# State-space mixer and expert layer on one core: tiles of 4 states x 32 rows instead of 16 states x 8 heads

**Trace summary.** One profiled execution on the slowest core, in us unless ns is written; L12 is line 12 of the kernel. 1 busy time (PEld: TensorE's weight loads), 2 busy tenths in 40 slices (PEclk: granted clock), 3 DMA queues, 4 the chain that ended last, 5 costly groups with the idle time before them and its releaser, 6 DMA issues. The chain is left out here.

```text
span 669.0 us, 8684 instructions
## 1 busy us (share of the span) xinstructions
PE 544.7 (81%) x2448; PEld 275.4 (41%) x2448; DVE 537.5 (80%) x890; ACT 435.6 (65%) x867; POOL 438.7 (66%) x402
## 2 busy tenths in 40 slices
PE   4708562789998989988999799898999895898696
PEld 1203110334552555444543455344635453355364
DVE  4248799999989978999999978998899889884300
ACT  2424842497679856796789566976788575483254
POOL 0025575477878778678867866877877777586133
PEclk9957675799999979999999999998999797899699
DMA  7399999988998899789988997889988997750000
GB/s 217 115 292 394 327 309 393 323 265 293 392 358 278 286 391 344 232 278 370 391 298 278 345 397 262 278 294 380 338 263 288 363 389 245 234 195 0 17 1 16
DMA packets 110134, 186.15 MB, mean 278 GB/s; under 512 B 9902, under 2 KB 23366, under 8 KB 110086
## 3 DMA queue, kind: packets, MB, share of 16 engines
q1 hardware_dynamic: 110086, 185.60, 80.5%
HBM read 141.52 MB, written 44.04 MB: 277 GB/s over the span
## 5 line engine op out<-in xcount | busy, mean ns | idle before, releaser
L422 POOL TENSOR_TENSOR prod<-state,cmat 128x512 f32<-128x512 f32 x256 | 320.4, 1272 | 114.1 <-DVE state L850 105.0
L490 ACT ACTIVATE rows<-rows,neg_a 128x512 f32<-128x512 f32 x256 | 176.2, 719 | 46.3 <-DMA rows<-spread 46.2
L831 DVE TENSOR_TENSOR ps_dr<-rows,ps_ab 128x512 f32<-128x512 f32 x256 | 173.0, 676 | 25.4 <-DMA rows<-spread 20.2
L850 DVE TENSOR_TENSOR_SCAN state<-rows,carry,ps_dr 128x512 f32<-128x512 f32 x128 | 162.5, 1270 | 7.7 <-ACT rows L490 6.7
L850 DVE TENSOR_TENSOR_SCAN state<-rows,ps_dr 128x512 f32<-128x512 f32 x128 | 154.9, 1210 | 17.1 <-ACT rows L490 16.9
L743 PE MATMUL ps_c<-xn2T,w 128*128 128x512 f32 x224 | 126.0, 645 | 9.1 <-ACT hid L528 9.1
L762 PEld LDWEIGHTS ps_c<-w,hid 128*128 128x128 f32 x896 | 115.2, 199 | 31.4 <-issue 29.7
L762 PE MATMUL ps_c<-w,hid 128*128 128x128 f32 x896 | 126.6, 289 | 0.0
L528 ACT ACTIVATE hid<-ps_c,b 128x512 f32<-128x512 f32 x112 | 77.2, 689 | 60.1 <-PE ps_c L743 59.6
L469 POOL TENSOR_TENSOR acc<-scaled,acc 128x512 f32<-128x512 f32 x56 | 71.2, 1271 | 32.1 <-ACT scaled L538 31.5
L656 PE MATMUL ps_y<-prod,cst 128*32 128x512 f32 x512 | 73.0, 641 | 18.2 <-POOL prod L422 18.2
(11 more groups left out here) (135 smaller groups left out, 525.9 us busy)
## 6 DMA issues: line engine op xcount, KB each, us to landing
rows<-spread SPq DMA_DIRECT2D x512, 256.0 KB, 6.2
spread<-val SPq DMA_DIRECT2D x32, 1280.0 KB, 9.7
xt<-x_in SPq DMA_DIRECT2D x8, 256.0 KB, 5.1
xres<-x_in SPq DMA_DIRECT2D x8, 256.0 KB, 5.8
block_out<-acc SPq DMA_DIRECT2D x8, 256.0 KB, 5.5
w<-w_in SPq DMA_DIRECT2D x1, 1024.0 KB
cw_b<-conv_w_in SPq DMA_DIRECT2D x1, 512.0 KB, 5.4
cst<-consts_in SPq DMA_DIRECT2D x1, 226.0 KB, 2.7
```

The costliest lines, as they stand in the source:

```text
L422: pool.tensor_tensor(prod[:, n_mod(i), :], state[:, n_mod(i), :], cmat[:, par, :], ALU.mult).then_inc(s_pr, 1)
L490: act.activation(rows[:, 0, i % AHEAD, :], rows[:, 0, i % AHEAD, :], ACT.Exp, scale=neg_a[:, d:d + 1]).then_inc(s_de, 1)
L831: dve.tensor_tensor(ps_dr[i % DRB][:, :], rows[:, 1, i % AHEAD, :], ps_ab[par][:, :], ALU.mult).then_inc(s_dr, 1)
L850: dve.tensor_tensor_scan(state[:, n_mod(i), :], rows[:, 0, i % AHEAD, :], ps_dr[i % DRB][:, :], initial, ALU.mult, ALU.add).then_inc(s_h, 1)
```

**Timings so far.**

- median of 3 runs: 666.42 us
- profiled execution's own time: 670.83 us
- its span: 669.0 us
- busy PE / PEld / DVE / ACT / POOL: 544.7 / 275.4 / 537.5 / 435.6 / 438.7 us
- DMA: 186.15 MB, mean 278 GB/s
- first scan starts, last scan starts: 44.2 us, 608.0 us
- 140 to 220 us: busy DVE / POOL / ACT, DMA share: 76.15 / 62.15 / 64.84 us, 0.94
- 600 to 669 us: busy DVE: 15.4 us

**Computes.**

```
x = x + ssm(layernorm(x));  x = x + experts(layernorm(x))       # x: (4, 1024, 128), float32
# ssm, for each of 8 heads, 32 channels d, 16 states n
xin, z = split(xh @ W_in);  xc = silu(causal_conv4(xin));  dtr, B, C = split(xc @ W_xp)
dt = softplus(dtr @ W_dt + b_dt);  A = -exp(A_log)
h[d,n] = exp(dt[d] * A[d,n]) * h[d,n] + dt[d] * B[n] * xc[d]     # over time
y[d] = sum_n h[d,n] * C[n] + Dp[d] * xc[d];  out = (y * silu(z)) @ W_out
# experts: router, top 2 of 8, relu hidden layer of 256, weighted sum
```

**Modification.** A tile now has 4 states of 32 channel rows. The 4 tiles of a set (same channels, other states) share their dt and dt*x rows, which are loaded once per set from a single DRAM copy, each row read for four partitions. B and C are copied to SBUF, written to DRAM four times and loaded as four tiles each. The decay has buffers of its own, and the drive lies in SBUF. The three PSUM banks of the drive go to the expert layer, which now has two banks for hidden and two for outputs; the jobs of the projections alternate between two banks. The slot tables are new. At the start TensorE runs four products on a zeroed drive buffer.

```diff
+SETS = 6
+DEC = 6
+DRV = 3
+BEFORE = 4
@@ buffers
-        rows = sb("rows", [P, 2, AHEAD, TOK])
-        spread = nc.dram_tensor("spread", [2, 2, NT, COPIES, P, TOK], F32, kind="Internal").ap()
+        rows = sb("rows", [P, 2, SETS, TOK])
+        decay = sb("decay", [P, DEC, TOK])
+        drive = sb("drive", [P, DRV, TOK])
+        bc_own = sb("bc_own", [P, 2, TOK])
+        bc = sb("bc", [P, 2, NQ, TOK])
+        spread = nc.dram_tensor("spread", [2, 2, NT, P, TOK], F32, kind="Internal").ap()
+        bc_all = nc.dram_tensor("bc_all", [2, 2, NQ * H, NS, NS, TOK], F32, kind="Internal").ap()
@@ SyncE
+            def spread_bc(c, w, par):
...
+                for k in range(NS):
+                    sp.dma_start(bc_all[par, w, :, k, :, :], bc_own[:, w, :]).then_inc(s_bw[w], 16)
+            def fetch_set(c, T, R, par):
...
+                    source = spread[par, w, T, 32 * R:32 * R + 32, :].unsqueeze(1).to_broadcast([32, NS, TOK])
+                    sp.dma_start(rows[:, w, n % SETS, :], source).then_inc(s_ld[w][n % SETS], 16)
+            def fetch_bc(c, w, S, par):
...
+                source = bc_all[par, w, H * S:H * S + H, :, :, :].rearrange("h l m t -> (h l m) t")
+                sp.dma_start(bc[:, w, S, :], source).then_inc(s_bl[w][S], 16)
@@ GpSimd
-                pool.tensor_tensor(prod[:, n_mod(i), :], state[:, n_mod(i), :], cmat[:, par, :],
+                pool.tensor_tensor(prod[:, n_mod(i), :], state[:, n_mod(i), :], bc[:, 1, S, :],
@@ ScalarE
-                act.activation(rows[:, 0, i % AHEAD, :], rows[:, 0, i % AHEAD, :], ACT.Exp,
+                act.activation(decay[:, n % DEC, :], rows[:, 0, place, :], ACT.Exp,
@@ TensorE
+                pe.wait_ge(s_zero, 1)
+                for _ in range(BEFORE):
+                    pe.matmul(ps_r[:, :], drive[:, 0, 0:P], drive[:, 0, :], start=True, stop=True)
@@ VectorE
-                dve.tensor_tensor(ps_dr[i % DRB][:, :], rows[:, 1, i % AHEAD, :], ps_ab[par][:, :],
+                dve.tensor_tensor(drive[:, n % DRV, :], rows[:, 1, place, :], bc[:, 0, S, :],
                                   ALU.mult).then_inc(s_dr, 1)
-                dve.tensor_tensor_scan(state[:, n_mod(i), :], rows[:, 0, i % AHEAD, :], ps_dr[i % DRB][:, :],
+                dve.tensor_tensor_scan(state[:, n_mod(i), :], decay[:, n % DEC, :], drive[:, n % DRV, :],
                                        initial, ALU.mult, ALU.add).then_inc(s_h, 1)
```

More of the change, by code:

```diff
@@ L84 @@
[L84 to L94, removed]
+BEFORE = 4
+PE_AT = dict(turn=1, in0=4, in1=5, in2=5, in3=6, dtr=14, dt0=14, dt1=15, c=17, b=20, y=4, out=5, turn2=9,
+             route=13)
@@ new lines @@
+ACT_AT = dict(norm=0, xnT=1, cv0=4, cv1=8, silu=11, dtr=11, sp00=12, sp01=13, sp02=14, sp10=17, sp11=17,
+              sp12=18, c=18, b=21, norm2=10, turn2=11, expo=15)
+DVE_AT = dict(stat0=0, stat1=1, stat2=2, dt0=34, dt1=42, gate0=43, gate1=10, x2=15, cstat0=15, cstat1=16,
+              cstat2=16)
+POOL_AT = dict(rstd=0, mul0=17, mul1=20, rstd2=6)
+SP_AT = dict(xt=3, store=13, residual=10, spread00=14, spread10=17, spread01=26, spread11=20, bc0=25, bc1=16)
+SET0_AT = [20, 27, 31, 31]
+SET1_AT = [8, 9, 12, 12]
@@ new lines @@
+B_AT = [28, 33, 37, 40]
+C_AT = [30, 37, 43, 44]
+ROUTE_AT = [25, 26, 27, 28, 30, 31, 31, 32, 32, 33, 34, 35, 36, 36, 37, 38, 38]
+HIDDEN_AT = [13, 13, 17, 17, 17, 17, 18, 19, 22, 23, 23, 24, 28, 31, 31, 31]
+RELU_AT = [12, 12, 15, 15, 16, 18, 21, 23, 24, 26, 28, 30, 30, 30, 31, 31]
+EXPERT_AT = [16, 16, 17, 18, 19, 19, 23, 23, 28, 28, 31, 31, 32, 33, 33, 33]
+SCALE_AT = [19, 19, 23, 27, 30, 30, 35, 35]
+ADD_AT = [20, 25, 26, 28, 34, 34, 46, 47]
+HIDDEN_LAST = [12, 16, 16, 16, 17, 17, 18, 18, 18, 18, 18, 21, 28, 28, 30, 31]
@@ L96 @@
+RELU_LAST = [14, 14, 14, 14, 15, 15, 19, 19, 21, 23, 30, 32, 35, 38, 40, 40]
+EXPERT_LAST = [16, 17, 18, 18, 18, 18, 18, 18, 25, 25, 30, 31, 32, 39, 40, 40]
+SCALE_LAST = [19, 19, 20, 25, 32, 41, 44, 44]
+ADD_LAST = [18, 20, 21, 31, 31, 41, 48, 50]
 Y_AT = 6
 K_ID, K_YSEL = 0, 128
-K_HM1 = K_YSEL + NQ * 32
+K_HM1 = K_YSEL + 32
 K_HM2 = K_HM1 + H
@@ L105 @@
 K_HMX = K_HM3 + H
-K_TURN = K_HMX + H
-K_END = K_TURN + P
-COPIES = 5
+K_END = K_HMX + H
 C_CB = 0
@@ L241, in build @@
         s_xc = sem("xc_silu")
-        s_b = sem("b_ready")
-        s_c = sem("c_ready")
+        s_bc = [sem("b_ready"), sem("c_ready")]
+        s_bw = [sem("b_written"), sem("c_written")]
+        s_bl = [[sem(f"{name}_loaded_{S}") for S in range(NQ)] for name in ("b", "c")]
         s_spa = sem("softplus_act")
@@ L247, in build @@
         s_wr = [[sem(f"spread_{w}{T}") for T in range(NT)] for w in range(2)]
-        s_ld = [[sem(f"{name}_rows_{r}") for r in range(AHEAD)] for name in ("dt", "dx")]
+        s_ld = [[sem(f"{name}_rows_{r}") for r in range(SETS)] for name in ("dt", "dx")]
         s_de = sem("decay_ready")
@@ L313, in steps, with set_of @@
             step(None, None, None, n_chunks - 1, 0)
-        def fetched(c, i):
-            return 16 * (DI // AHEAD * c + i // AHEAD + 1)
+        def set_of(c, i):
+            T, S, R = tile_of(i)
+            n = 2 * NS * c + NS * T + R
+            return n % SETS, 16 * (n // SETS + 1)
         def nonneg(eng, s, value):
@@ L349, in spread_out @@
                     nonneg(sp, s_h, DI * (c - 1))
[L350 to L369, removed]
+                sp.dma_start(spread[par, w, T, :, :], val[:, w, T, :]).then_inc(s_wr[w][T], 16)
+            def spread_bc(c, w, par):
+                sp.wait_ge(s_bc[w], c + 1)
+                nonneg(sp, s_pr if w else s_dr, DI * (c - 1))
+                for k in range(NS):
+                    sp.dma_start(bc_all[par, w, :, k, :, :], bc_own[:, w, :]).then_inc(s_bw[w], 16)
+            def fetch_set(c, T, R, par):
+                n = 2 * NS * c + NS * T + R
+                old = n - SETS
+                for w, used in ((0, s_de), (1, s_dr)):
+                    sp.wait_ge(s_wr[w][T], 16 * (c + 1))
+                    if old >= 0:
+                        sp.wait_ge(used, DI * (old // (2 * NS)) + DT * (old % (2 * NS) // NS) + DT - NS + old % NS + 1)
+                    source = spread[par, w, T, 32 * R:32 * R + 32, :].unsqueeze(1).to_broadcast([32, NS, TOK])
+                    sp.dma_start(rows[:, w, n % SETS, :], source).then_inc(s_ld[w][n % SETS], 16)
+            def fetch_bc(c, w, S, par):
+                sp.wait_ge(s_bw[w], 16 * NS * (c + 1))
+                if c > 0:
+                    sp.wait_ge(s_pr if w else s_dr, DI * (c - 1) + DT + NS * S + NS)
+                source = bc_all[par, w, H * S:H * S + H, :, :, :].rearrange("h l m t -> (h l m) t")
+                sp.dma_start(bc[:, w, S, :], source).then_inc(s_bl[w][S], 16)
             def opening():
@@ L376, in opening @@
                     spread_out(0, w, 0, 0)
-                for i in range(AHEAD):
-                    fetch(0, i, 0)
+                spread_bc(0, 0, 0)
+                fetch_set(0, 0, 0, 0)
+                fetch_bc(0, 0, 0, 0)
+                for R in range(1, NS):
+                    fetch_set(0, 0, R, 0)
+                fetch_bc(0, 0, 1, 0)
+                spread_bc(0, 1, 0)
+                for S in range(2):
+                    fetch_bc(0, 1, S, 0)
                 for w in range(2):
                     spread_out(0, w, 1, 0)
+                for S in range(2, NQ):
+                    for w in range(2):
+                        fetch_bc(0, w, S, 0)
             def step(ca, cb, cc, cd, par):
@@ L388, in step @@
                                     spread_out(ca, w, T, par)
[L389 to L392, removed]
+                    for w in range(2):
+                        if ca is not None and i == SP_AT[f"bc{w}"]:
+                            spread_bc(ca, w, par)
+                        for S in range(NQ):
+                            at = (C_AT if w else B_AT)[S]
+                            if ca is not None and i == at:
+                                fetch_bc(ca, w, S, par)
+                            if cb is not None and cb > 0 and i + DI == at:
+                                fetch_bc(cb, w, S, 1 - par)
+                    for T in range(NT):
+                        for R in range(NS):
+                            if T == 0 and ca is not None and i == SET0_AT[R]:
+                                fetch_set(ca, T, R, par)
+                            if T == 1 and cb is not None and i == SET1_AT[R]:
+                                fetch_set(cb, T, R, 1 - par)
                     if i == SP_AT["store"] and cd is not None:
@@ L419, in product @@
                     nonneg(pool, s_y, NR * c + i // NS - 1)
-                if i == 0:
-                    pool.wait_ge(s_c, c + 1)
-                pool.tensor_tensor(prod[:, n_mod(i), :], state[:, n_mod(i), :], cmat[:, par, :],
+                S = tile_of(i)[1]
+                if i < DT and i % NS == 0:
+                    pool.wait_ge(s_bl[1][S], 16 * (c + 1))
```

(142 more changed lines are left out.)

116 lines of the change are left out of this document (42 added, 74 removed).

**Effect.** Slower: a run takes 34.6% more time than it did.

The kernel after the change takes 897.99 us (897.59 to 898.6, 3 runs) against 666.42 us before: a ratio of 1.3464, with a 95% interval of 1.3415 to 1.3512. The profiled execution has a span of 895.8 us.

The account below looks back on a forecast made before the run. It took VectorE and GpSimd, excluding each other, to bound the kernel: 2.99 us per tile, 765 us for 256, plus 71 for GpSimd's expert additions and 104 outside the scans, gave 940 us, range 730 to 1000.

Parts of the forecast that it names:

- The assumption that carried it: Drive and scan: VectorE instructions with two SBUF inputs exclude GpSimd, so a tile costs the sum of both engines.
- The sum: Whole kernel: 765 us for 256 tiles, 71 for GpSimd's expert additions and 104 outside the scans make 940 us.
- 2.99 us per tile: Each of 256 tiles: drive 0.58, scan 1.14 and GpSimd's product 1.27 us, 765 us in all.
- 71 us for GpSimd's additions: Expert layer: 56 GpSimd additions of 1.27 us each add 71 us to the tiles' time.
- 104 us outside: Before and after the stretch of scans: 104 us, taken over from the kernel before.
- most of VectorE's waits for loads and decays would go: Before drives and scans: less DMA work can return mostly idle time, 25.4 us before drives, 6.7 and 16.9 before scans.
- TensorE's four products on zeros at the start: Opening: the four products on zeros can shorten only this part, by 2 or 3 us.
- The rival: Drive and scan: two SBUF inputs don't contend with GpSimd, VectorE stays at 1.9 us per tile, about 640 us; faster 0.15.

**Why the prediction was right, and where its sum was off.**

**The main cause.** For each of 256 tiles VectorE makes the drive, a product of two tensors, and scans with it, while GpSimd multiplies the states by C. The change moved the drive from PSUM to SBUF and B from PSUM to SBUF, so that VectorE's drive and its scan both read two tensors in SBUF while GpSimd reads there as well. The two engines then exclude each other for whole instructions: drive, product and scan take 2.79 us from one drive to the next, the sum of the three. In the kernel before, with just these two operands moved (ScalarE copies B) and nothing else of the change, the time went from 663.33 to 925.41 us; in the kernel after, with GpSimd's product cut from 512 to 4 columns, it fell from 897.99 to 662.61 us. The change itself measured 231.6 us, from 666.42 to 897.99.

**The assumption that carried it.** The prediction took the two engines' times as a sum. The trace before showed only VectorE operations with one input shutting GpSimd out or waiting for it: a cast that stretched a product from 1.27 to 1.62 us, and an operation on 128x4 that took 1.25 us. That two SBUF inputs do the same was said to be an assumption. It held, for the drive (73 us when it alone had them) and for the scan (156 us when it alone had them). The Trainium skill, SBUF — State Buffer, "Who interferes with whom", says that a VectorE instruction with two SBUF inputs contends with a GpSimd instruction that reads SBUF. The traces agree, with scans of up to 2.30 us beside a product and of 1.28 where the product was all but gone. The same section says that one with at most one SBUF input, outside certain modes, doesn't contend; the trace with B alone moved agrees: scans with one tensor in PSUM kept 1.21 and 1.27 us, also under products without a gap.

**The sum.** It forecast 940 us, with 2.99 us per tile, 71 us for GpSimd's additions and 104 us outside. A tile measured 2.79 us in undisturbed stretches: the product holds VectorE up for 1.13 us and not 1.27, and the scan takes 1.08 us behind it and not 1.14. That is 0.20 us by 256, 51 us too much, and it is the term that was mis-sized. It was partly made up for: 801.9 us from first to last scan less 714 for the tiles leaves 88 us, where 71 had been put down for 56 additions of GpSimd. In that stretch the trace has 51 additions and 14 multiplications for dt*x, which the sum had left out; at 1.13 us each, an estimate from the products, these 65 would be 73 us. VectorE is idle there for 8.6 us, and the remaining 6 were not separated. Outside the scans it was 93.9 us, 10 fewer than forecast. That the total came within 5% is in part these errors offsetting each other. With 714, 88 and 94 one has the span of 896 us.

**What the change gives back.** That most of VectorE's waits for loads and decays would go was right: 50.2 us of idle time before drives and scans became 12.8. It brings little here, as the two engines' sum sets the end. The kernel before with both operands moved and all else kept took 925.41 us, so that loads, tiles, banks, slots and zeros together return about 27 us; as it was timed once, and single runs of the kernel before lie up to 5 us apart, the parts are rough. By the starts of the scans it is 5.9 us in the opening, 16.3 between first and last scan and 5.6 behind. In the whole change the first scan starts 8.2 us earlier. TensorE's four products on zeros at the start, for which 2 or 3 us had been said, have 2.3 of these: without them it starts at 38.3 instead of 36.0 us. From the first dt to its decay it is 6.7 us where it was 10.5; that this comes from writing one copy to DRAM and not five fits the two traces and was not run by itself.

**The rival.** If two SBUF inputs didn't contend, the time was to be about 640 us. The run with GpSimd's products cut to 4 columns comes nearest to that, at 662.61 us, but the additions and other full passes of GpSimd still contend in it, and it leaves work out. What this design would take with a PSUM operand in each VectorE instruction wasn't tried, since the banks are given away.

**What to carry to other kernels.**

Before moving an operand from PSUM to SBUF, count the SBUF inputs of each VectorE instruction that runs beside GpSimd: with two, price the stretch as the sum of the engines' times, not as the longer of them. Here it was 2.79 us from drive to drive, and 1.78 where GpSimd's product was all but gone. If only one of two VectorE instructions can be spared, spare the longer: here the scan alone cost 156 us, the drive alone 73. A VectorE that is 99.7% busy can be waiting inside its instructions: here the scans' mean was 1.94 to 2.05 us where their shortest took 1.21 to 1.25, and the idle time before them, 6.7 us in all, shows nothing of it.

**What was not expected of the hardware.**

- A GpSimd instruction of almost no work is held too: the 128x4 copy of the carry took a mean of 1027 ns after the change and 187 ns before, and a product of 128x4 took 0.56 us beside a drive.
- The excluded time is recorded as busy time of the instruction that waits, on both engines: GpSimd's 256 products count 446.1 us where they counted 320.4, and VectorE's 256 scans 510.7 where they counted 317.4.
- Which engine waits differs from pair to pair. With the drive alone reading two SBUF inputs, a drive that began within 0.02 us of a product took 0.67 us and the product 1.81, while one that began 0.56 us into a product took 1.27 and the product 1.26. Over the run the drive grew by 0.11 us on average (676 to 790 ns) and the product by 0.26 (1272 to 1537).
- The place of the output did not matter: the drive written to SBUF with one SBUF input took a mean of 660 ns in a kernel where GpSimd multiplies beside it, and 676 into PSUM.
